# Building a selection matrix per edge tile from a per-partition scalar instead of three at a time from broadcast tensors

## What was changed

`sel` is built for one edge tile at each step, also for the edge tiles beyond 17. The operation is a comparison of the 128 node numbers with one scalar of each partition (`tensor_scalar`) in place of a comparison of two broadcast tensors (`tensor_tensor`). VectorE waits only for the place of that one step, and the semaphore `sel` counts 17 a node tile, not 6.

```diff
-SELW = 3
-NSEL = -(-ST // SELW)
@@ VectorE, node numbers of the next tile
-                        dve.wait_ge(S["sel"], g * NSEL)
+                        dve.wait_ge(S["sel"], g * ST)
@@ VectorE, each step
                 def other_half(k, g, x, t):
-                    if k % SELW == 0 or k == ST:
-                        if k == 0:
-                            dve.wait_ge(S["iota"], g + 1)
-                        w = min(SELW, ST - k) if k < ST else 1
-                        a = ring(k)
-                        dve.wait_ge(S["seg"], free_at(g, k + w - 1 if k < ST else ST))
-                        if k == ST:
-                            dve.wait_ge(S["segx"], x + 1)
-                        built = dve.tensor_tensor(
-                            sel[:, a:a + w, :], of_tile(g).unsqueeze(1).to_broadcast([P, w, P]),
-                            dstT[:, bass.ds(t, w)].unsqueeze(2).to_broadcast([P, w, P]), ALU.is_equal)
-                        if k < ST:
-                            built.then_inc(S["sel"], 1)
+                    if k == 0:
+                        dve.wait_ge(S["iota"], g + 1)
+                    dve.wait_ge(S["seg"], free_at(g, k))
+                    if k == ST:
+                        dve.wait_ge(S["segx"], x + 1)
+                    built = dve.tensor_scalar(sel[:, ring(k), :], of_tile(g), dstT[:, bass.ds(t, 1)], None, ALU.is_equal)
+                    if k < ST:
+                        built.then_inc(S["sel"], 1)
@@ TensorE, the whole steps
-                        pe.wait_ge(S["sel"], g * NSEL + (k // SELW + 1))
+                        pe.wait_ge(S["sel"], g * ST + (k + 1))
```

## The computation

```python
x = x + _L0_gnn_ref(_layernorm(x), src, dst, ...)      # src, dst: 100000 edges, dst sorted
# each of the two layers:
agg = segment_sum(h[src], dst, num_segments=n_nodes)   # n_nodes = 6250, rows of 512
deg = segment_sum(ones_like(dst), dst, num_segments=n_nodes)
h_neigh = agg / maximum(deg, 1.0)[:, None]
h = relu(h @ W_self + h_neigh @ W_neigh + b)
# then the experts, which the change doesn't touch
x = x + _L0_ffn_ref(_layernorm(x)[None], ...)[0]
```

## The kernel as it stood

| what | value |
|---|---|
| median of 3 runs | 3152.08 us (3149.96 to 3157.16) |
| the profiled execution | 3154.12 us, span 3152.3 us |
| PE (TensorE matmul) busy | 2783.2 us, 88% |
| DVE (VectorE) busy | 2010.2 us, 64% |
| ACT (ScalarE) busy | 1446.0 us, 46% |
| POOL (GpSimd) busy | 2121.4 us, 67% |
| chain that ended last | PE 48%, POOL 21%, DMA 11%, issue 10%, DVE 3% |

### Its profile

One profiled execution on the slowest core, in us unless ns is written; L12 is line 12 of the kernel. 1 busy time (PEld: TensorE's weight loads), 2 busy tenths in 40 slices (PEclk: granted clock), 3 DMA queues, 4 the chain that ended last, 5 costly groups with the idle time before them and its releaser, 6 DMA issues.

```text
span 3152.3 us, 64888 instructions
## 1 busy us (share of the span) xinstructions
PE 2783.2 (88%) x12188; PEld 2051.9 (65%) x12189; DVE 2010.2 (64%) x4721; ACT 1446.0 (46%) x2703; POOL 2121.4 (67%) x2212
## 2 busy tenths in 40 slices
PE   1498888888889998899999999999986999999997
PEld 0366666666567675576777776776765777777775
DVE  7455555555556664677777777777764666666665
ACT  4444434434444443444444444444433555555554
POOL 0577766767667775777777777777743566556665
PEclk9999999989989999899999999999988999999998
DMA  7788878878877775877777877777765554555443
GB/s 285 230 260 278 273 255 269 260 243 259 265 254 228 220 223 163 276 232 244 235 240 245 242 239 243 234 244 236 239 206 131 134 132 77 132 134 134 76 78 64
DMA packets 234400, 662.98 MB, mean 210 GB/s; under 512 B 46496, under 2 KB 48090, under 8 KB 227184
## 3 DMA queue, kind: packets, MB, share of 16 engines
q0 software_dynamic: 151392, 464.53, 53.6%
q10 hardware_dynamic: 60660, 127.29, 11.2%
q1 hardware_dynamic: 22300, 70.69, 6.2%
HBM read 550.67 MB, written 111.69 MB: 210 GB/s over the span
## 4 chain that ended last, share of the span: by engine, by line
PE 48%; POOL 21%; DMA 11%; issue 10%; DVE 3%; ACTq 3%; ACT 2%; SPq 1%; DVEq 1%; POOLq 0%
PE ps L1584 23%; POOL store_all L687 20%; PE ps L1610 7%; PE ps L1619 6%; PE ps L1620 5%; DMA store_all<-h_scratch,srcT 4%; DMA out<-store_all,idx_s 3%; DVE r_lo L1208 1%; ACTq L368 1%; DMA store_all<-xn_scratch,srcT 1%; DMA m_g<-gate_scratch,idx_g 1%; PE ps L1720 1%; PE ps L1732 1%; DMA store_all<-in_x 1%; PE ps L1639 1%
## 5 line engine op out<-in xcount | busy, mean ns | idle before, releaser
L822 ACT ACTIVATE r_hi<-store_all 128x512 fp32r x1190 | 720.9, 626 | 676.3 <-SPq L569 330.9
L687 POOL DMA_INDIRECT store_all<-xn_scratch,srcT x782 | 824.0, 1054 | 304.0 <-issue 220.9
L687 POOL DMA_INDIRECT store_all<-h_scratch,srcT x782 | 832.3, 1064 | 262.6 <-issue 224.3
L1208 DVE TENSOR_TENSOR r_lo<-store_all,r_hi 128x512 fp32r<-128x512 f32 x1190 | 805.4, 687 | 311.0 <-ACT r_hi L822 308.7
L1619 PE MATMUL ps<-r_hi,sel 128*128 128x512 f32 x1190 | 581.7, 489 | 46.1 <-DVE r_lo L1208 45.2
L1610 PE MATMUL ps<-store_all,sel 128*128 x980 | 540.2, 633 | 0.0
L1196 DVE TENSOR_TENSOR sel<-iota_g,dstT 128x384 fp32r (+4 forms) x602 | 319.0, 530 | 282.7 <-PE ps L1610 230.1
L1620 PE MATMUL ps<-r_lo,sel 128*128 128x512 f32 x1190 | 492.0, 413 | 0.0
L1584 PE MATMUL ps<-wts,sT 128*128 128x512 f32 x1176 | 423.4, 473 | 0.0
L1584 PE MATMUL ps<-wts,aT 128*128 128x512 f32 x1176 | 374.4, 427 | 0.0
L1584 PE MATMUL ps<-wts,m_hT 128*128 x1224 | 327.0, 418 | 27.2 <-DVE m_hT L1464 22.3
(11 more groups left out here) (268 smaller groups left out, 3477.3 us busy)
## 6 DMA issues: line engine op xcount, KB each, us to landing
expert_weights_scratch<-w_both ACTq DMA_DIRECT2D x64, 512.0 KB, 5.2
wts<-expert_weights_scratch SPq DMA_DIRECT2D x32, 1024.0 KB, 9.6
store_all<-in_L_ffn_W ACTq DMA_DIRECT2D x64, 256.0 KB, 6.5
self_t<-xn_scratch ACTq DMA_DIRECT2D x49, 256.0 KB
self_t<-h_scratch ACTq DMA_DIRECT2D x49, 256.0 KB
store_all<-in_x ACTq DMA_DIRECT2D x49, 256.0 KB
store_all<-xn_scratch,srcT POOLq DMA_INDIRECT x782, 4.3
store_all<-h_scratch,srcT POOLq DMA_INDIRECT x782, 4.2
```

Source lines behind the costliest of these rows:

```text
L687: pool.indirect_dma_start(rows[:, t % SLOTS, :], None, rows_d, bass.IndirectOffsetOnAxis(ap=srcT[:, t:t + 1], axis=0)).then_inc(s_rows[t % ...
L822: act.activation(r_hi[:, ring(k), :], slot_of(t), ACT.Copy) \
L1208: dve.tensor_tensor(r_lo[:, ring(k), :], slot_of(t), r_hi[:, ring(k), :].bitcast(F32), ALU.subtract).then_inc(S["lo"] if k < ST else S["lo ...
```

## On the chip

Run time stayed within half a per cent, up by 0.44%.

The changed kernel takes 3165.54 us (median, 3159.24 to 3168.37) against 3151.08 us for the kernel before in the same comparison. The ratio is 1.0044, with a 95% interval of 1.0034 to 1.0055: slower by about 14 us.

The account below looks back on a forecast made before the run. The prediction took GpSimd's gathers to bound the second layer, and VectorE neither. Minus up to 10 us from the finer wait, plus up to 15 us from later `r_lo`, the rest off the path: 3153 us, range 3137 to 3183.

Parts of the forecast that it names:

- VectorE bounds neither layer, and more work on it goes off the path.: Both layers: VectorE's busy share would rise from 64% to about 71% of the span and still bound neither layer.
- 17 builds at 332 ns against 3.24 us, about 230 us more of busy time.: VectorE, each of 98 node tiles: 5.6 us of single builds replace 3.24 us, about 2.4 us more each.
- The second layer is bound by GpSimd's gathers, 832.3 us busy and 262.6 us of gaps.: Second layer: gathers and the gaps between them make 1094.9 us, about the whole of that layer.
- The finer wait gives slack and up to 10 us.: VectorE's wait before builds, 230.1 us: it can run up to six steps ahead, giving minus up to 10 us.
- Up to 15 us where a later `r_lo` reaches TensorE.: TensorE's waits for `r_lo`: a later `r_lo` adds up to 15 us to the sum.
- crowded steps: Second layer, where VectorE's routing hooks crowd: late builds could double TensorE's 24.4 us waits; 3205 us at worst, both layers suffering.
- The first layer at nothing.: First layer: TensorE's 104.1 us in 1000 of `r_lo` waits laid to late rows and ScalarE's hooks; no term in the sum.

## Afterwards

### Why the prediction held in its range and missed in its middle

The main cause of the 14 us is the place of one build in 17. A node tile takes 17 steps, each with a selection matrix `sel` that VectorE builds, and in 12 of them VectorE also owes TensorE the low half `r_lo` of the gathered rows. At step 16, the last, of a node tile of the second layer VectorE waits for TensorE's last dense product, adds the residual, and only then makes `r_lo`. The single build of `sel` now stands between the two and makes TensorE wait 0.46 us instead of 0.26. With that one build issued a step ahead, and everything else of the change kept, the kernel took 0.9995 times the time of the kernel before (0.9983 to 1.0006), where the changed kernel took 1.0044 (1.0034 to 1.0055); the second layer went from 1055.4 to 1039.4 us, 16 us less. The waits at step 16, summed over that layer, account for 7.4 of them (20.3 to 12.9 us); in the same layer the time that TensorE's granted clock stood at 0.50 (1.2 GHz) fell from 99.0 to 75.1 us.

The 14 us are a balance, though, and the other two terms of it haven't been isolated. With the step 16 build out of the way the second layer was 12.8 us faster than the 1052.2 us of the kernel before, so the rest of the change gives about 13 us there. And the 31 node tiles of the first layer that also split the experts' weights took 11.0 us more in that same kernel (772.2 against 761.2 us), 15.6 us more in the changed one (776.8).

- **"VectorE bounds neither layer, and more work on it goes off the path."** Right for the load. With all 17 builds kept and two of them moved a step ahead the ratio was 1.0006 (0.9992 to 1.0020) at the same VectorE busy time, 2057.7 us. It was wrong for the place: an instruction is on the path by where it stands, which neither a busy share of 64% nor a room of 22.3 us in each node tile shows.
- **"17 builds at 332 ns against 3.24 us, about 230 us more of busy time."** Mis-sized. The mean was 292 ns, and instructions overlap: single builds in a row started 0.20 us apart, a build of three tiles held VectorE for 0.48 us. Busy time rose by 44 us. A duration in the rows isn't the time until the next instruction starts; that is read from a timeline. The Trainium skill ("Perfetto Trace Analysis", Optimizing Scalar/DVE Operations) gives about 60 ns of engine time that each VectorE instruction adds on SBUF, and says that the profiled latency is about twice that overhead, half of it overlapping with the next instruction. The trace agrees: three single builds take 0.60 us where one of three tiles takes 0.48, 0.06 us for each of the two added. Those are two operations; with the old one alone, single builds started 0.202 us apart in the median, which gives 0.065 us.
- **"The second layer is bound by GpSimd's gathers, 832.3 us busy and 262.6 us of gaps."** Unproven by that sum: the busy time and all idle time of an engine make up the length of the layer on any engine. That GpSimd waited only 11.9 us in 1000 for free slots is the better sign. In node tiles in which TensorE has no other stall and its full clock, the length followed TensorE's wait: 20.47, 20.65 and 20.88 us with none, one and two builds ahead of step 16's `r_lo`. The gathers come close behind: 16 of them at the shortest, 0.951 us and a gap of 0.30 us each, are 20.0 us. In most other node tiles both vary. The gathers' busy time was 832.3 us before, 828.9 in the changed kernel and 814.7 with the step 16 build moved, where the layer took 1052.2, 1055.4 and 1039.4 us; which of the two follows the other wasn't tested.
- **"The finer wait gives slack and up to 10 us."** The slack came: where VectorE had stood 230.1 us for TensorE's matmuls of whole rows ahead of its builds, it now stood 2.1 us. In the first layer it turned into waits for ScalarE (in 1000 us, for the transposed sum `aT` 0.2 us before and 44.1 us after, for `r_hi` 191.0 and 229.4 us). In the second layer the rest of the change gave about the size forecast, 12.8 us, once the step 16 build was out of the way; TensorE's waits for `r_lo` in 1000 us were then 21.2 us, against 24.4 before and 29.1 in the changed kernel. That it was the finer wait is argued, not shown: no run changed that wait alone.
- **"Up to 15 us where a later `r_lo` reaches TensorE."** Right in kind and size: 16 us in the second layer. The forecast set it against the gain of the finer wait, and there the two did nearly cancel (1052.2 to 1055.4 us). But it was looked for in crowded steps, where VectorE would fall behind. It sits in one step of a node tile, behind a wait.
- **The first layer at nothing.** This is the step that moved the result off the middle. Its long stalls of TensorE were put down to late rows and ScalarE, "not the selection", and no term stood for it in the sum. It is there that the profiled execution of the changed kernel lost 15.6 us. That the total still fell into the range of 3137 to 3183 us owes something to its width of 46 us.

Step 1 of the first layer is the second such place. There the build delays `r_lo` by 0.19 us and a node tile without another stall by about 0.1 us (19.03 to 19.14 us). Moving that build alone left a ratio of 1.0020 (1.0009 to 1.0032). The two parts don't add up to the whole neatly: moving step 16's alone brought back everything, moving both no more (1.0006), and the intervals of these two overlap.

What stays open lies in the 31 node tiles of the first layer. They took 761.2 us in the kernel before and 760.3 with three scalar builds in a row. In every profiled execution with single builds they took longer: 776.8 us in the changed kernel, 772.2 with step 16 moved, 770.6 with step 1 moved, 771.6 with both, 776.8 with a second build ahead of each of these two, 767.9 with the old operation one tile at a time. In most of these node tiles TensorE stands about 3 us for the first `r_lo`, and in each its granted clock falls to 0.50 (1.2 GHz) for a stretch after a stall; in the longer ones that stretch lasted about twice as long, and such a node tile took some 25.7 us instead of 24.0. Over the 31 they add up to 136.5 us in the kernel before, 163.8 in the changed kernel and 160.4 with step 16 moved. From the start of an `r_hi` matmul to that of its `r_lo` matmul there were 573 ns in the median at that clock and 314 at the full one, so 27 us more at it are some 12 us lost, an estimate that covers most of the 15.6. These are single executions. Why building one by one should lengthen the time at the lower clock wasn't settled.

### What to carry to other kernels

Before an instruction that several steps share is split into one for each step, look for the steps in which the engine comes out of a wait and another engine already waits for its next result: there even 0.19 us is paid in full, once a loop. Keep the work that depends on nothing late ahead of that wait, as the old grouping did by accident. The finer wait with the moved build came out even here (0.9995), with one layer faster and the other slower, and a busy share says nothing about either. And when a few node tiles give a sum that matches the total, check it against the length of the whole layer: here 14 us were expected from such a sum and the second layer, which was to give 9 of them, grew by 3.3 us.

### What the runs showed of the hardware

A comparison with a scalar of the partition was no faster than one of two broadcast tensors at 128 float32 elements to a partition: 280 against 283 ns in the median over 1680 builds each. The Trainium skill ("VectorE: DVE Perf Modes", The perf-mode tier table) lists float32 `tensor_scalar` from SBUF at twice the rate of `tensor_tensor`, for 2048 elements; at 128 elements these runs don't show it. The kernel that differed only in this operation was yet slower (1.0079 against 1.0044), which its build times don't explain.
